# Weighted value sums of the plain attention: 32 queries of exponentials as the loaded operand, results by token

### What is the reference?

```python
scores = einsum('bhqd,bhkd->bhqk', q, k) / sqrt(8)      # masked in layer 0, 2a and 3
p = softmax(scores, axis=-1)                             # [b, 16 heads, 128 queries, 128 keys]
o = einsum('bhqk,bhkd->bhqd', p, v)                      # [b, 16, 128, 8]
out = o.transpose(0, 2, 1, 3).reshape(b, 128, 128) @ Wo + bo
```

### What was edited?

`weigh` swaps the operands. For each head it loads 32 queries of `ex` (128 keys x 32) into one of the four column tiles of TensorE and moves the 9 columns of `vaug` past them, four times per head: 64 products per call in place of 16, and the result has queries on the partitions and 16 x 9 columns. The copy to `oT` and `turn_sums` go, `divide` reads the bank of `weigh` itself, the attention has 12 steps in place of 14, and the list of turns is another one. The setting of four banks to zero at the start goes too.

```diff
-STEPS = 14
+STEPS = 12
...
-CONSTS = 20
+CONSTS = 16
...
                     def weigh(b):
                         ps = open_bank("g", *k, "o", b)
                         for j in range(BANDS):
                             taken(*k, "sT", b, j)
                             for i in range(HB):
-                                mm = nc.tensor.matmul(ps[32 * i:32 * i + D + 1, j * P:(j + 1) * P],
-                                                      vaug[s][:, b, HB * j + i, :], ex[s][:, j, i, :],
-                                                      start=True, stop=True)
+                                h = HB * j + i
+                                for c in range(STRIPS):
+                                    mm = nc.tensor.matmul(ps[band_rows(c), h * (D + 1):(h + 1) * (D + 1)],
+                                                          ex[s][:, j, i, band_rows(c)], vaug[s][:, b, h, :],
+                                                          start=True, stop=True)
                         filled(mm, *k, "o", b)
-
-                    def turn_sums(b):
-                        taken(*k, "o", b)
-                        ps = open_bank("g", *k, "oT", b)
-                        for j in range(BANDS):
-                            mm = nc.tensor.transpose(ps[:, j * P:(j + 1) * P], oT[b][s][:, j * P:(j + 1) * P], ident[:])
-                        filled(mm, *k, "oT", b)
...
-                    turn_sums(0)
-                    yield "unit"
                     yield "unit"
                     weigh(1)
-                    yield "unit"
-                    turn_sums(1)
                     yield "unit"
...
-                    taken(*k, "oT", NB - 1)
+                    taken(*k, "o", NB - 1)
...
-                    evacuate(oT[0][s][:], *k, "o", 0)
                     yield "unit"
                     exps(1, (*k, "o", 0))
...
-                    evacuate(oT[1][s][:], *k, "o", 1)
...
-            for i in (4, 5, 6, 7):
-                nc.vector.memset(bank[i][:], 0.0).then_inc(sem["consts_set"], 1)
...
                     def divide(b):
-                        o = take(*k, "oT", b)[:].rearrange("p (h d) -> p h d", d=32)
+                        o = take(*k, "o", b)[:, 0:H * (D + 1)].rearrange("p (h d) -> p h d", d=D + 1)
```

More of the change, by code:

```diff
@@ L70 @@
 TURNS = (
[L71 to L79, removed]
+    "10000000000000000009c42eb06a9b35cf03a8d5c2fea029c93e59369b2c7ff2230c7183c4c4930a708bcb00144dd448ad18"
+    "02462448017ffafea7504fffa6beb6ae1b8db9f375ba91af5be733e6d3105224beb5a580b9e751660d17c6648b6e9ad57ffc"
+    "53105092293ec09108e4a914e90a223318b0f3091105021ff1bbab15bff7432ad97ffcf9bbdd7abb42b654ea9dc0be784013"
+    "a5096cd24b2aed14811c9a20f9edb7f7b4fa8a89c7a036c64465d1500337abc659275e61c222aa2917ebfbb8f5f5634189d4"
+    "e81e6548c2b45054ac509f3f00d378e6520156cfdf7ee68174a1b5abc14ba4ec488112b6d28deab5a592439f9846226db7bb"
+    "7b8153878b623692ebc0f948015adb22e773516035fe8c860aada6f9bb8268976570cae4db82e5571055aee0949a9b9d8a2b"
+    "3dca922a55ed7f7331083b95870f8bb85707d2285b5aa0c9a9dea8394deac149a56eedcf423e4992e4d2accdf830cd2b05b5"
+    "ac19276bafe60023f60022108208504c21138dfe09610df8108bf4a57ffd393fe7bff7ffffffffffffffffffffffffff2fdf"
+    "ff")
 RINGS = {"t": (0, 1, 2, 3), "s1": (0, 1), "s2": (2, 3), "g": (4, 5, 6, 7)}
@@ L1655, in divide @@
                             att_tok[s][:, b, :].rearrange("p (h d) -> p h d", d=D), o[:, :, 0:D],
-                            rden[s][:, b, :].unsqueeze(2).to_broadcast([P, H, D]), ALU.mult), *k, "oT", b)
+                            rden[s][:, b, :].unsqueeze(2).to_broadcast([P, H, D]), ALU.mult), *k, "o", b)
                     def maxima(b, j):
@@ L1692, in attend @@
                     yield "unit"
+                    yield "unit"
                     if tail is not None:
                         tail_shares(tail)
-                    yield "unit"
                     yield "unit"
```

### What did one profiled run look like?

How to read it: one execution, slowest core, us unless ns; L and a number is a source line. 1 busy time by engine, 2 the same in 40 slices (tenths; PEclk the granted TensorE clock), 3 DMA queues, 4 the chain that set the end, 5 groups by cost and what they waited for, 6 DMA issues and landing times. The chain is left out here.

```text
span 3319.4 us, 75265 instructions
## 1 busy us (share of the span) xinstructions
PE 2696.8 (81%) x30002; PEld 1844.0 (56%) x30002; DVE 1985.8 (60%) x6643; ACT 1326.4 (40%) x3058; POOL 632.4 (19%) x847
## 2 busy tenths in 40 slices
PE   5777798966688898898898888988888988978853
PEld 2343577743376775564564664654654655747542
DVE  3556544555654346676776766766776767765532
ACT  2333344433366663334434334434334434335421
POOL 0111212223321111112112111112112111110223
PEclk7778899987789998999999999998999989989876
DMA  7300356600156640000000000000000000015264
GB/s 266 117 20 19 110 171 204 200 25 28 62 162 205 186 132 8 6 4 16 1 5 14 2 7 12 2 8 11 2 8 10 2 10 5 4 38 166 66 178 136
DMA packets 146699, 217.99 MB, mean 66 GB/s; under 512 B 20393, under 2 KB 99249, under 8 KB 146225
## 3 DMA queue, kind: packets, MB, share of 16 engines
q1 hardware_dynamic: 134064, 188.00, 18.3%
q0 software_dynamic: 12288, 25.19, 2.5%
HBM read 160.03 MB, written 53.08 MB: 64 GB/s over the span
## 5 line engine op out<-in xcount | busy, mean ns | idle before, releaser
L1185 ACT ACTIVATE ex<-bank 128x512 f32<-128x512 f32 x896 | 473.2, 600 | 561.8 <-PE bank L466 332.3
L1661 DVE TENSOR_REDUCE mx<-bank 128x4 bf16<-128x512 f32 x640 | 406.0, 683 | 143.0 <-PE bank L430 72.0
L991 POOL TENSOR_TENSOR rstd<-vare,power 128x2 f32<-128x2 f32 x192 | 137.1, 714 | 1461.2 <-DVE vare L1452 1460.8
L555 PE MATMUL bank<-qm,expert 128*128 128x128 f32 x1872 | 265.3, 287 | 24.1 <-DMA expert<-in_moe 9.1
L1000 POOL DMA_INDIRECT sent<-tail_tok,pos x192 | 189.9, 989 | 437.2 <-DVE pos L1589 393.9
L555 PEld LDWEIGHTS bank<-qm,expert 128*128 128x128 f32 x1872 | 240.2, 200 | 38.1 <-issue 24.0
L380 PE MATMUL bank<-hT,wproj 128*128 128x256 f32 x736 | 243.2, 427 | 13.0 <-ACT hT L1144 5.6
L476 PE MATMUL bank<-ex,vaug 128*9 128x128 f32 x5120 | 211.6, 287 | 49.8 <-issue 23.5
L563 PE MATMUL bank<-expert,hid 128*128 128x128 f32 x1560 | 223.8, 284 | 25.1 <-issue 11.4
L458 PE MATMUL bank<-qm,kf 32*128 32x512 f32 x1280 | 221.2, 747 | 22.0 <-ACT ex L1185 13.7
L1060 POOL TENSOR_TENSOR oT<-oT 128x128 f32<-128x128 f32 x256 | 117.0, 457 | 619.2 <-DVE oT L1789 618.8
(11 more groups left out here) (206 smaller groups left out, 4766.1 us busy)
## 6 DMA issues: line engine op xcount, KB each, us to landing
expert<-in_moe SPq DMA_DIRECT2D x78, 578.0 KB
expert<-in_moe SPq DMA_DIRECT2D x78, 512.0 KB
expert<-in_moe SPq DMA_DIRECT2D x78, 384.0 KB
sent<-zeros SPq DMA_DIRECT2D x8, 2560.0 KB, 12.8
ex<-sent SPq DMA_DIRECT2D x234, 64.0 KB
answered<-qm SPq DMA_DIRECT2D x234, 64.0 KB
ctxT<-ctx_kept SPq DMA_DIRECT2D x32, 128.0 KB
wproj<-in_wproj SPq DMA_DIRECT2D x1, 3072.0 KB
```

Of the source, the lines that this page charges most:

```text
L555: mm = nc.tensor.matmul(ps[:, chunk(c)], expert[s][:, t % SLOTS, chunk(c)], t_turned[s][:, t % 2, :], start=True, stop=True)
L1185: give(nc.scalar.activation(ex[s][:, i], ps[:].rearrange("p (i q) -> p i q", i=4), ACT.Exp, scale=SCALE), *key)
L1661: give(nc.vector.tensor_reduce(mx[s][:, b, HB * i:HB * i + HB], ps[:].rearrange("p (i k) -> p i k", i=HB), AX.X, ALU.max), *k, "s", b, i)
```

### How fast was the old version?

| what | us |
|---|---|
| median of 3 runs (3320.92 to 3328.52) | 3323.81 |
| the profiled execution | 3322.0 |
| its span in the trace | 3319.4 |
| TensorE matmuls busy | 2696.8 (81%), x30002 |
| TensorE weight loads busy | 1844.0 (56%), x30002 |
| VectorE busy | 1985.8 (60%) |
| ScalarE busy | 1326.4 (40%) |
| GpSimd busy | 632.4 (19%) |
| ScalarE copies into `oT` (line 1144), x160, 600 ns each | 96.0 |
| ScalarE idle before those copies, for the matmuls of line 476 | 113.5 |
| VectorE idle before the reciprocal (line 1653), for the transposes of line 485 | 238.5 |
| TensorE: unread matmuls of line 371, x736 | 193.4 |

### What did the forecast say?

The prediction took TensorE, busy 81% of the span, to bound the plain attentions most. Its 70 us of added work less about 50 us back gave about 20 us more, 3342 us, with 3265 to 3425 holding it 8 times in 10.

### Did it help?

Change in run time: +3.9%.

The change makes the kernel slower: 3453.93 us against 3322.58 us, a ratio of 1.0394 with a 95% interval from 1.0378 to 1.041. The profiled execution's span grew from 3319.4 to 3440.3 us.

The account below looks back on a forecast made before the run.

Parts of the forecast that it names:

- TensorE gains 70 us of work: In `weigh` on TensorE: 1.92 us a call against 1.48 us, so 0.44 us more, 70 us in 160 calls.
- 15 ns a record: Pace taken from the router's product, 16 records between 2020.93 and 2021.17; 128 records of `weigh` then take 1.92 us.
- about 50 us come back: In the attention's chain: without ScalarE's copy, its handover and the turning-back, and with two steps fewer, 50 us are regained.
- 256 instructions may outrun their supply: At `weigh`'s products, beyond the sum: instructions arrive too slowly, a further 0.5 us a call, giving 3420 us; slower 0.54.
- the sum: Whole kernel: 70 us more TensorE work less 50 us back, about 20 us more than before, 3342 us.
- the extra work might sink into slack: On TensorE, 19% idle with filler beside it: only the shorter chain and saved waits count, about 3280 us; faster 0.38.

### Why was the prediction wrong?

The main cause of the 131 us is that TensorE is not supplied with the instructions of the new products. A call went from 64 + 8 instructions (16 products of two records and 4 transposes of one, each record with a load) to 256, and TensorE needs only 1.2 us for them. In the profile the idle time before these products rose from 88.6 to 173.7 us, with 163.8 us of it ended by nothing but issue. The 212 gaps inside the products (over 0.54 us from one start to the next) sum to 193.1 us, against 40 gaps and 33.2 us before: 133.4 us beside GpSimd's indirect transfers and 56.9 us at boundaries of the 16 KB instruction packets, each of 256 instructions. Two runs show both parts: with the indirect transfers replaced by plain ones of another engine, all gaps away from the boundaries vanished in both kernels, 45 gaps at boundaries (81.6 us) stayed in the changed kernel and none in the old one, and the change cost 94 us in place of 131. With the same list of turns and 64, 128 and 256 instructions a call, the idle time on issue was 7.0, 50.7 and 163.8 us.

The new list of turns was not tried with the old products, but the two traces can be laid beside each other. Cut at every fortieth part of the matmuls that both kernels have, they give 40 pairs of stretches. In 22 of them the changed kernel has less than 2.5 us of gaps; they hold 41 of its 160 calls and took 1.9 us longer in all. The other 18 hold 119 calls and took 118.7 us longer. (With 24 stretches it is 12.6 us in those that hold 45 calls, and 108.0 us in those that hold 115.) So the time is lost where the products stall, and hardly where the list and the new products are there without stalls.

The second cause is TensorE's granted clock. Counted in the clock's records, TensorE spent 904.6 us at the lower of its two levels (1.2 GHz, not 2.4), against 667.7 us before, and the matmuls that the change does not touch are by themselves busy 62.6 us more. The stalls and the lower clock go together. Of 56 calls of the changed kernel that began at full clock and had a distance of 0.5 us or more between two products, 44 had the lower clock 3 us behind their end; of 74 with none of 0.3 us, 8 had it (in the old kernel 1 of 98). That the stalls cause it is argued from this count and not shown by a run of its own. Two runs show that it need not be all of it: a kernel that loads all 128 queries at once had hardly a stall (7.0 us on issue) and yet the lower clock behind nearly every call, and the kernel with four products a call (11.9 us on issue) was still 752.1 us at the lower level.

The steps of the prediction in turn:

- That TensorE gains 70 us of work, at 15 ns a record and 1.92 us a call, was wrong in sign. A call that is fed holds TensorE for 1.19 us at full clock, where the old call and its turning-back held it for 0.99 + 0.49 us: 0.29 us less and not 0.44 us more. Products and transposes together are busy 37.1 us less than before. The 15 ns were read from a burst of 16 records of the router, from its start to the start of the next matmul, 244 ns. The trace has its 16 starts within 135 ns, so 9.0 ns apart; the other 109 ns are the change to the next matmul, which a call of 128 records pays once and not eight times. In the new call the records are 8.5 ns apart.
- That about 50 us come back by the missing copy and turning-back is not borne out. TensorE's 26.7 us of waiting for the copy did go. But all its idle time away from these products fell by 14.9 us only, and with the products cut to four a call, without copy and turning-back, the kernel took 3241.14 us, 76 us less than the old one, though its products were busy 242 us less than the old products and transposes. That kernel has a wait of its own for the exponentials (137.6 us), so what the missing copy is worth by itself stays open.
- That 256 instructions may outrun their supply was the right mechanism, but it stood as the tail of the slow side, at 0.5 us a call and 3420 us. It measured 163.8 / 160 = 1.02 us of idle on issue a call, 0.86 us more than before. This is the step that failed most: the sum put it at nothing. The 23.5 us of idle on issue already at the old products, with 38 of their 40 gaps beside GpSimd's indirect transfers, were its warning.
- The clock had no term at all. The other matmuls, unchanged in form and count, are by themselves busy 62.6 us more, beside 85.1 us more of idle time at the products.
- That the extra work might sink into slack, at 3280 us, was the rival for faster. There was no extra work to sink; the stalls sit in TensorE's own order, and what comes next in that order, the other stream's work too, starts behind them.

The direction was right by luck: the sum had the kernel slower by array work, which fell, and left out the stalls and the clock, which made it slower. The size was not: 3342 us were expected and 3453.93 measured, above the 3425 of the range.

### What carries over to other kernels?

Splitting a matmul into narrower tiles pays in array time and costs in instructions, and both must be priced: here four times the products were 37 us less busy and 85 us more idle. When a burst brings some hundred instructions in one or two microseconds, count them against the packets in which the instruction queue brings them, look whether the present burst already shows idle time on issue, and look what GpSimd does at that time. Take the pace of a small matmul from the starts within a burst, and add the change to the next matmul once, and give TensorE's clock a term of its own wherever a stage gets new gaps or long loads with few columns moved.

### What was not expected of the hardware?

- While GpSimd issues indirect transfers (0.96 us each), TensorE's short products came in groups of one to five records every 0.7 or 1.4 us, for 9 us in the call that was looked at. In the kernel before, 38 of the 40 long gaps in its products were of this kind; with plain transfers from SyncE none was left. How GpSimd's work slows TensorE's instructions, no run here shows.
- Replacing all 384 indirect transfers by plain ones, which leaves the routing of rows out, made the old kernel 7.0% faster (3097.27 us), far more than the 33.2 us of those gaps; TensorE's idle time fell from 622.6 to 477.1 us and its mean clock rose from 0.900 to 0.924.
- At the boundary of an instruction packet TensorE went on about 1.4 us behind the end of the packet's transfer, which takes 1 us itself; the gaps there were 1.8 us in the mean (45 gaps, 81.6 us, in the changed kernel without indirect transfers).
- A float32 product that loads 128 columns and moves 9 took 110 ns a record, one that loads 64 in two column tiles 29 ns, one that loads 32 in four column tiles 8.5 ns: the narrow tiles are worth a factor of three in array time for the same computation (3.41 us a call against 1.08 us).
